# Recommendation model on one core: ScalarE fetches the last table's vectors of three more tiles row by row

### What does this kernel compute?

```python
x = relu(relu(relu(dense @ bot_w0.T + b) @ bot_w1.T + b) @ bot_w2.T + b)      # 13 -> 512 -> 256 -> 128
ly = vmap(lambda W, idx: W[idx])(emb_W, lS_i)                                  # 26 x 2048 x 128
T = concatenate([x[:, None, :], transpose(ly, (1, 0, 2))], axis=1)             # 27 vectors a sample
Z = einsum('bid,bjd->bij', T, T)
R = concatenate([x, Z[:, LI, LJ]], axis=1)                                     # 128 + 351
p = sigmoid(relu(relu(R @ top_w0.T + b) @ top_w1.T + b) @ top_w2.T + b)        # 479 -> 1024 -> 1024 -> 1
```

### What does the change do?

ScalarE fetches the last table's rows for tiles 6, 11 and 14 into a buffer of their own, in five places of each phase, of 4, 4, 9, 8 and 5 rows, until 384 rows are fetched; in tile 0's phase only the last two places count. GpSimd leaves out the gather of the last table in these tiles too. SyncE still fetches for nine tiles, with 8 in place of 9 and 13 in place of 14.

```diff
-TILES_BY_ROW = (2, 3, 5, 7, 9, 10, 12, 14, 15)
+TILES_BY_ROW = (2, 3, 5, 7, 8, 10, 12, 13, 15)
+TILES_BY_ACT = (6, 11, 14)
+ROWS_BEHIND = {("pairs", 1): 4, ("flat",): 4, ("z turn", 1): 9, ("x",): 8, ("turn", 6): 5}
...
+        spare_act = sb("spare_act", [P, len(TILES_BY_ACT), D], F32)
...
-                    if f == BY_ROW and k in TILES_BY_ROW:
+                    if f == BY_ROW and k in TILES_BY_ROW + TILES_BY_ACT:
                         continue
...
+            act_numbers = [act.alloc_register(f"act_number{n}") for n in range(max(ROWS_BEHIND.values()))]
+            fetched = [0]
+
+            def fetch_rows(count):
+                nth, first = divmod(fetched[0], P)
+                if nth == len(TILES_BY_ACT):
+                    return
+                if fetched[0] == 0:
+                    act.wait_ge(list_step, 4)
+                end = min(first + count, P)
+                act.load(act_numbers[0:end - first], row_at[TILES_BY_ACT[nth]:TILES_BY_ACT[nth] + 1, first:end])
+                for p, number in zip(range(first, end), act_numbers):
+                    at = bass.RuntimeValue.of_register_unchecked(
+                        number, min_val=0, max_val=(TABLES * ROWS - 1) * ROW_BYTES)
+                    nc.scalar.dma_start(spare_act[p:p + 1, nth, :].bitcast(mybir.dt.uint8),
+                                        table_bytes[0:1, bass.ds(at, ROW_BYTES)]).then_inc(rows_by_act[nth], 16)
+                fetched[0] += end - first
...
+                    if (kind, *n) in ROWS_BEHIND and (i.number > 0 or kind in ("x", "turn")):
+                        fetch_rows(ROWS_BEHIND[(kind, *n)])
...
-                by_row = k.by_row and u == NU - 1
-                lacking = k.nth_by_row + k.by_row if u == NU - 1 else 0
+                by_row, by_act = k.by_row and u == NU - 1, k.by_act and u == NU - 1
+                lacking = k.nth_by_row + k.by_row + k.nth_by_act + k.by_act if u == NU - 1 else 0
                 pe.wait_ge(gathered[u], k.count(16 * count, 16 * (count - lacking)))
...
+                if by_act:
+                    pe.wait_ge(rows_by_act[k.nth_by_act], 16 * P)
                 for c in range(count):
                     row_of = ring[:, first + c, :]
+                    if by_act and first + c == BY_ROW:
+                        row_of = spare_act[:, k.nth_by_act, :]
```

More of the change, by code:

```diff
@@ L119, in __init__ @@
         self.by_row = number in TILES_BY_ROW
+        self.by_act = number in TILES_BY_ACT
         self.nth_by_row = sum(t < number for t in TILES_BY_ROW)
+        self.nth_by_act = sum(t < number for t in TILES_BY_ACT)
     def count(self, each, plus):
@@ L212, in dlrm @@
         list_in, list_step = sem("list_in"), sem("list_step")
+        rows_by_act = [sem(f"rows_by_act{n}") for n in range(len(TILES_BY_ACT))]
         rows_by_sp = [sem(f"rows_by_sp{n}") for n in range(PLACES)]
@@ L508, in _ @@
                 phase(PHASE, Tile(n), Tile(n - 1))
+            assert fetched[0] == P * len(TILES_BY_ACT)
             phase(LAST, None, Tile(NT - 1))
```

### Where does the old version spend its time?

The page is one execution under the profiler, slowest core; times in us unless marked ns, Lnnn a source line. Parts: engine busy times, 40 slices in busy tenths (PEclk is TensorE's granted clock), DMA queues, the critical chain, the costliest instruction groups (busy, mean ns, idle before and its releaser), DMA issues.

```text
span 553.6 us, 10568 instructions
## 1 busy us (share of the span) xinstructions
PE 519.4 (94%) x3192; PEld 441.6 (80%) x3192; DVE 270.6 (49%) x584; ACT 229.4 (41%) x505; POOL 388.2 (70%) x414
## 2 busy tenths in 40 slices
PE   3999789999999999999998989999998999989996
PEld 2788669898989888787877878798887889788875
DVE  7798774353544444353444435344442545343442
ACT  4467645343433424252533424353432435334341
POOL 6777777777777777777777777777777777777100
PEclk9999899999999999999999999999998999999999
DMA  7675743333333333333333333333333333333100
GB/s 161 167 206 127 211 88 57 53 56 55 54 55 55 58 54 55 54 57 53 55 54 55 55 55 55 55 56 55 55 53 58 53 55 56 54 54 54 20 0 2
DMA packets 21193, 37.18 MB, mean 67 GB/s; under 512 B 10913, under 2 KB 12321, under 8 KB 21137
## 3 DMA queue, kind: packets, MB, share of 16 engines
q0 software_dynamic: 13024, 26.70, 31.2%
q1 hardware_dynamic: 7872, 9.61, 6.0%
q10 hardware_dynamic: 240, 0.20, 0.1%
HBM read 36.46 MB, written 0.01 MB: 66 GB/s over the span
## 4 chain that ended last, share of the span: by engine, by line
PE 46%; POOL 32%; issue 12%; DVE 3%; DMA 3%; ACT 3%; POOLq 0%; DVEq 0%; ACTq 0%
POOL ring L401 32%; PE banks L854 14%; PE banks L795 12%; PE banks L711 7%; PE turned L729 4%; PE banks L830 3%; DMA ring<-tables,rows 3%; PE banks L804 3%; PE banks L835 2%; PE banks L813 1%; PE banks L770 1%; ACT z_rows L497 1%; ACT w_top L426 1%; DVE h L647 1%; DVE w_top L585 1%
## 5 line engine op out<-in xcount | busy, mean ns | idle before, releaser
L401 POOL DMA_INDIRECT ring<-tables,rows x407 | 387.0, 951 | 126.1 <-issue 120.7
L854 PE MATMUL banks<-w_top,z 128*128 128x512 f32 x768 | 197.1, 403 | 2.8 <-ACT z L500 1.0
L854 PEld LDWEIGHTS banks<-w_top,z 128*128 128x128 f32 x768 | 139.3, 189 | 32.7 <-ACT z L500 5.2
L795 PEld LDWEIGHTS banks<-vecs 128*123 128x123 f32 x1024 | 114.1, 188 | 2.9 <-ACT vecs L432 1.3
L795 PE MATMUL banks<-vecs 128*123 128x104 f32 x1024 | 115.0, 270 | 1.1 <-ACT vecs L432 1.1
L663 DVE COPY dots<-banks 32x208 f32<-32x208 f32 (+1 forms) x128 | 67.7, 529 | 71.6 <-PE banks L795 69.8
L432 ACT ACTIVATE vecs<-turned 128x512 f32<-128x512 f32 (+1 forms) x56 | 56.6, 1012 | 111.0 <-PE turned L729 110.7
L481 ACT ACTIVATE dots<-banks 32x208 f32<-32x208 f32 x128 | 67.9, 531 | 70.2 <-PE banks L795 68.8
L592 DVE COPY vecs<-turned 128x512 f32<-128x512 f32 (+1 forms) x56 | 56.0, 999 | 49.7 <-PE turned L729 49.1
L729 PE MATMUL turned<-ident,ring 128*128 128x128 f32 x407 | 62.9, 275 | 13.0 <-DMA ring<-tables,rows 9.0
L729 PEld LDWEIGHTS turned<-ident,ring 128*128 128x128 f32 x407 | 48.6, 142 | 24.5 <-issue 18.8
(11 more groups left out here) (72 smaller groups left out, 390.0 us busy)
## 6 DMA issues: line engine op xcount, KB each, us to landing
spare<-tables SPq DMA_DIRECT2D x1152, 0.5 KB
ring<-tables,rows POOLq DMA_INDIRECT x407, 3.4
staged<-top_w SPq DMA_DIRECT2D x12, 512.0 KB, 4.3
staged<-bot_w SPq DMA_DIRECT2D x1, 512.0 KB, 3.8
b_rows<-top_b SPq DMA_DIRECT2D x1, 512.0 KB, 5.7
w_rows<-top_w SPq DMA_DIRECT2D x1, 512.0 KB, 7.0
staged<-dense SPq DMA_DIRECT2D x6, 64.0 KB, 2.4
staged<-dense SPq DMA_DIRECT2D x3, 128.0 KB, 4.1
```

The lines of the kernel that those rows point to most:

```text
L401: nc.gpsimd.indirect_dma_start(out=ring[:, f, :], out_offset=None, in_=table_rows, in_offset=bass.IndirectOffsetOnAxis(ap=rows[:, k, f:f + ...
L795: last = nc.tensor.matmul(dot_banks[n][0:DOT_ROWS, g // 4, g % 4 * P:g % 4 * P + 4 * TABLES], group.rearrange("p q f -> p (q f)")[:, 0:DOT ...
L854: last = nc.tensor.matmul(C[:, c, :], z0[:, zs, k, :], w_top1[:, k, ws, outputs(c)], start=at == 0, stop=at == len(products) - 1)
```

### How fast was the old version?

| | before |
|---|---|
| median of 3 runs | 555.2 us (554.77 to 555.79) |
| profiled execution, own time | 555.26 us |
| its span in the trace | 553.6 us |
| mean granted TensorE clock (share of full) | 0.993 |
| PE busy | 519.4 us (94%) |
| POOL busy | 388.2 us (70%) |
| DVE busy | 270.6 us (49%) |
| ACT busy | 229.4 us (41%) |
| gathers by GpSimd | 407 |
| rows fetched by SyncE | 1,152 |

### What was expected?

GpSimd's gathers were taken as the bound: three fewer give 555.2 - 3.75 = 551.5 us, with TensorE's added 10 to 13 us fitting into 13.9 us of slack. Predicted 551.9 us, range 551.0 to 557.5.

### Did it help?

New time over old: 1.016, so slower.

The changed kernel takes 564.04 us (median of 4 runs, 562.57 to 565.28) against 555.07 us of the kernel before (4 runs): a ratio of 1.016 with a 95% interval of 1.0146 to 1.0174, so 9 us slower. The forecast was faster.

What follows compares the result with a forecast made beforehand.

Steps and rivals of the forecast that it cites:

- The gathers set the pace, and three fewer bring 3.75 us, as the tail stays.: GpSimd from the fifth tile on: 404 gathers in place of 407, 1.25 us apart, end 3.75 us earlier; tail length unchanged.
- A group of 8 rows holds ScalarE for about 3.5 us.: ScalarE's row fetches: 8 rows hold it about 3.5 us, judged by SyncE's 0.32 us a row plus loading row numbers.
- TensorE loses 0.8 to 1 us per tile, 10 to 13 us in all, which just fits into 13.9 us of slack under the gathers.: TensorE over 13 tiles: ScalarE's issues cost 0.8 to 1 us a tile, 10 to 13 us, within 13.9 us of slack.
- a gap of 2.25 us: ScalarE between the group behind x and the last copy out of the transposes: copy and dots come about 1 us late.
- a few tenths at flat: ScalarE's group behind the copies of the pairs' dots: it delays flat, the first layer's flat dots, by a few tenths of a us.
- The strongest way to the other side: Delays of 1.5 us a tile make TensorE the bound, 557.1 us; slower by over 0.2% had chance 0.29.

### Why was the prediction wrong?

The kernel became 9 us slower because ScalarE's row fetches delay the last copy out of the transposes, and with it the dots of the 13 tiles beside which rows are fetched. TensorE waits 14.4 us for that copy between 100 and 514 us and becomes the bound in place of GpSimd's gathers. With only the 8 rows behind x left out of each tile the kernel took 552.1 us on a chip where the kernel before took 556.23 us; with 8 rows left out behind the pairs and flat instead, it took 559.98 us. Of the 3.9 us that two tiles lost on average among the first five tiles, leaving out the group behind x took away 3.0 us, and leaving out the groups behind the pairs and flat 1.1 us.

- *The gathers set the pace, and three fewer bring 3.75 us, as the tail stays.* This was right. Without any fetch by ScalarE the kernel took 552.17 us against 556.23 us, a gain of 4.1 us, and the tail behind the last dots is 35.9 us against 35.8 us. But with the fetches this gain lies off the path: putting the three gathers back beside them left the time at 563.52 us.
- *A group of 8 rows holds ScalarE for about 3.5 us.* This was right: ScalarE was held for 3.7 us behind x, where SyncE's fetches in the kernel before give 0.85 + 2.92 = 3.8 us for 8 rows. The Trainium skill says in "DMA: Bandwidth & Descriptors", section "Issuing engines are not separate DMA queues", that initiating DMAs on several engines only saves sequencer time that is usually small relative to the DMA itself. The profile gives no time to landing for a row's own DMA to set beside it, but in this kernel the issuing time decides: a row costs 0.32 us of the issuing engine, and on ScalarE the next copy stands behind it.
- *TensorE loses 0.8 to 1 us per tile, 10 to 13 us in all, which just fits into 13.9 us of slack under the gathers.* This is the step that failed. From the dots of tile 1 to those of tile 15 the changed kernel needs 528.24 - 82.68 = 445.6 us, where 14 tiles at 29.90 us, the pace of TensorE alone in the kernel before, would need 418.6 us: 27 us lost, or 2.1 us over each of the 13 tiles with fetches. (About 1.6 us of this lie in the dots of tile 11, which took 7.05 in place of 5.41 us: from 402.1 to 409.1 us the mean granted clock was 0.76, after TensorE had waited 1.8 us for the last copy. Without them it is still 1.95 us a tile.) That is 13 us more than the slack; against the gathers of before, which left 17.6 us, the dots end up about 9 us later.
- *What was mis-sized in it.* The estimate was below its own terms: 3.5 us in a gap of 2.25 us is a delay of 1.25 us (1.5 us with the 3.8 us), and with a few tenths at flat the sum comes to about 1.5 us a tile, not 0.8 to 1. It also looked at the gap behind x in one kind of tile alone. ScalarE copies other units in the tiles of the other half: there a gap of 6.5 us before the last copy would have held either group, but the 9 rows behind z turn 1 and the 8 behind x both fall into it, and ScalarE was held for about 8.1 us. So the dots came 1.45 us late in one kind of tile and 1.05 us in the other. The group behind the pairs was sized at a few tenths; in the second kind, where it stands ahead of a copy and of flat, the time from the dots to the flat part grew by 1.25 us. Of this 0.4 us lie in the dots themselves (5.71 in place of 5.30 us), which were 5.37 us long without the group behind x and 5.77 us without those behind the pairs and flat. The issues beyond the gap, not their sum, make the loss: the 280 rows left without the group behind x cost about 0.5 us of TensorE a tile, which fits under the gathers, and the time was that of the kernel without any fetch by ScalarE (552.1 and 552.17 us).
- *The strongest way to the other side* (delays of 1.5 us a tile make TensorE the bound, 557.1 us) was the way it went, to 564.04 us, with 2.1 us a tile in place of 1.5.

That the group behind x can be placed elsewhere without a loss, with all 384 rows fetched, was not tried.

### What carries over to other kernels?

When work is put into an engine's idle time, walk along its order in every kind of tile and set each piece against the gap that stands there, adding up pieces that share one gap; an idle share of 59% said nothing here. Compare the sum of the delays with the slack to the next bound: by the sums above, this change would have gained some 4 us at 1 us a tile (an estimate, not run), and at 2 us it lost 9. In the trace after, "issue" in place of an engine as the releaser of a copy, with issues of the same engine right before it in the timeline, shows that the engine's own queue held it up.

### What did the runs show of the hardware?

An issue of one row on ScalarE takes 0.23 us in its queue (the median), and about 0.32 us from row to row (four rows took 1.44 us, eight 2.74 us), as on SyncE (16 rows in 5.09 us); a group has the loads of the row numbers on top, about 1 us for 8 (from the end of x at 173.49 to the first issue at 174.44 us). None of this is counted as busy: ScalarE shows 41% both before and after, while its queue entered the chain of waits with 17%.
